# Merged attention, layer and routing stage: centred output projection, one product for rows and logits, a ring of four halves for the payload

### What does this kernel compute?

```python
    x = x + _L0_conv_ref(_gn(x), ...)
    t = _to_tokens(x)
    t = t + _L1_attn_ref(_ln_t(t), ...)
    t = t + _L1_ffn_ref(_ln_t(t), ...)
    x = _from_tokens(t, x)
...
        res = _local_rel_attention(x, Wq, bq, Wk, bk, Wv, bv, Wo, bo, rel_bias)
        xs = _layer_norm(x + res, ln1_g, ln1_b)
        res = jax.nn.relu(xs @ W_lin + b_lin)
        xs = _layer_norm(xs + res, ln2_g, ln2_b)
        return xs
...
        logits = xt @ Wr + br
        top_p, top_idx = jax.lax.top_k(jax.nn.softmax(logits, axis=-1), 2)
        weights = top_p / top_p.sum(axis=-1, keepdims=True)
        xn = (xt - mu) * jax.lax.rsqrt(var + LN_EPS)
```

### Which lines change?

The output projection's weights and bias are multiplied by `center` once at the start, so that "o" adds a centred result to tokens that are centred already, and the step C1 with its product, and the scaled copy `c1g`, are gone: ACT squares the tokens themselves (`square`), ahead of the exponentials; V1, LIN, C2, V2 and ADD move one beat earlier. The gain of the first norm goes into the linear layer's weights (`ling`) and into `join`; its bias into constants of C2. TURN and JUDGE become one ordinary product with the identity and the router's weights side by side (`both_w`, 136 columns), read out by ACT (rows) and then by DVE (logits); it stands 8 beats behind 7 + 4h up to half 10 and 7, 6 and 5 beats behind it for 11, 12 and from 13 on. Groups are five pairs (0, 1) to (8, 9) and six single halves. The payload is a ring of four halves; a lift waits for the halves that had the same two places. The last four halves' second row set is made on ACT (`lettered`), and in the last three halves `l_xs` and `l_z` are made on DVE. The expert weights are scaled on ACT at the end, and the folding products are spread over eight beats. On DVE `note` (`noted_at` before, `turned_at(t - 1)` now) moves from ahead of `soft` to behind `close`. The diff's pieces stand in the order rows of a group on POOL, products on PE, work on ACT, work on DVE.

```diff
-    C1, V1, LIN, C2, V2, ADD, TURN, JUDGE = 0, 1, 2, 3, 4, 5, 6, 8
+    V1, LIN, C2, V2, ADD = 0, 1, 2, 3, 4
+    LATE = NS - 3
-    PARTS = [(0,)] + [(2 * g - 1, 2 * g) for g in range(1, 7)] + [(h,) for h in range(13, NS)]
+    PARTS = [(h, h + 1) for h in range(0, 10, 2)] + [(h,) for h in range(10, NS)]
+    RING = 4
-    def sent_by(g):
-        return sum(16 * 2 * tiles(h) for h in range(g % 2, g, 2))
+    def sent_by(h):
+        return sum(16 * 2 * TPC for i in range(h - h % 2) if i // 2 % 2 == h // 2 % 2)
+    def turn_beat(h):
+        return 7 + US * h + (8 if h <= 10 else 7 if h == 11 else 6 if h == 12 else 5)
     def beat_of(g, what):
-        if g == GRP - 1:
-            return 7 + US * LAST + TURN + (2, 2, 3, 3, 4)[what]
-        return PARTS[g][-1] * US + 16 + what
+        last = PARTS[g][-1]
+        steps = (0, 1, 2, 3, 4) if last < 12 else (0, 1, 2, 2, 3) if last == 12 else (0, 0, 1, 1, 2)
+        return turn_beat(last) + 2 + steps[what]
+    SHARES = [4 if len(PARTS[g]) > 1 else 2 if PARTS[g][-1] < 13 else 1 for g in range(GRP)]
...
+                        if late(g):
+                            pool.wait_ge(lettered, sum(tiles(i) for i in range(g) if late(i)) + k - a + 1)
+                        else:
+                            nc.gpsimd.tensor_scalar(pay[1][:, k, 0:P], pay[0][:, k, 0:P], ...)
...
-                        last = pe.matmul(p_m[:], wo[:], OT[s % 2][:], start=True, stop=True)
+                        last = pe.matmul(p_m[:], woc[:], OT[s % 2][:], start=True, stop=True)
...
-                        for k in range(TPC):
-                            last = pe.transpose(p_s[:, 1, k * P:(k + 1) * P], tile(h, k), ident[:])
+                        for k in range(TPC):
+                            o = k % 2 * (P + EXPERTS)
+                            last = pe.matmul(p_s[:, 1 + k // 2, o:o + P + EXPERTS], tile(h, k), both_w[:],
+                                             start=True, stop=True)
-                    h = at(t, C1)
-                        pe.matmul(p_s[:, 0], center[:], tokens(h), start=True, stop=True).then_inc(centered1, 1)
...
+                        act.activation(sq1[:], tokens(h), ACT.Square).then_inc(squared1, 1)
-                        act.activation(sq1[:], p_s[:, 0], ACT.Square).then_inc(squared1, 1)
-                        act.activation(c1g[:], p_s[:, 0], ACT.Copy, scale=g1).then_inc(kept1, 1)
-                        if q == 0 and g >= 2:
-                            act.wait_ge(sent[g % 2], sent_by(g))
+                        if h >= RING:
+                            act.wait_ge(sent[a // NT], sent_by(h))
+                for e in range(EXPERTS):
+                    act.activation(ew.w1[:, e, :], ew.w1[:, e, :], ACT.Copy, scale=ew.lng[:, e:e + 1])
...
+                    if h is not None and h >= LATE:
+                        scale_first(h)
+                    if h >= LATE:
+                        dve.tensor_tensor(z[:], c2g[:], sq2[:], ALU.mult).then_inc(scaled2, 1)
-                    h = noted_at(t)
+                    h = turned_at(t - 1)
-                    dve.wait_ge(judged, h + 1)
+                    dve.wait_ge(lifted, h + 1)
-                for e in range(EXPERTS):
-                    dve.tensor_scalar(ew.w1[:, e, :], ew.w1[:, e, :], ew.lng[:, e:e + 1], None, ALU.mult)
```

More of the change, by code:

```diff
@@ L1121, in tiles, with home, ring @@
         return len(PARTS[g]) * TPC
+    def home(h):
+        return h % RING * TPC
+    def ring(g):
+        return slice(home(PARTS[g][0]), home(PARTS[g][0]) + tiles(g))
     def routed(g):
@@ L1361, in rows @@
[L1361 to L1373, removed]
@@ L1378, in send, with paid_by @@
+                def paid_by(g):
+                    return sum(tiles(i) * (1 if late(i) else 2) for i in range(g + 1))
+                def send(g, part):
+                    a, n = home(PARTS[g][0]), tiles(g)
                     if part == 0:
@@ L1704, in roots @@
                         act.activation(ex[:, 0:n], dif[:, 0:n], ACT.Exp).then_inc(power, 1)
+                        if late(g):
+                            a = home(PARTS[g][0])
+                            act.wait_ge(shifted, g + 1)
+                            act.wait_ge(rooted, g + 1)
+                            for k in range(a, a + n):
+                                act.activation(pay[1][:, k, 0:P], pay[0][:, k, 0:P], ACT.Identity,
+                                               scale=inv[:, 1, k:k + 1], bias=nb[:, k:k + 1]).then_inc(lettered, 1)
                 for x in due(-1):
@@ L1919, in _ @@
                 for t in range(BEATS):
-                    h = noted_at(t)
-                    if h is not None:
-                        note(h)
+                    h = at(t, LIN)
+                    if h is not None and h >= LATE:
+                        scale_first(h)
                     h = at(t, C2)
@@ L1930, in _ @@
                         close(h)
+                    h = turned_at(t - 1)
+                    if h is not None:
+                        note(h)
                     for x in due(t)[:1]:
@@ L1988, in _ @@
                    .then_inc(final, 1)
-                dve.wait_ge(folded, 1)
-                for e in range(EXPERTS):
-                    dve.tensor_scalar(ew.w1[:, e, :], ew.w1[:, e, :], ew.lng[:, e:e + 1], None, ALU.mult)\
-                       .then_inc(final, 1)
+                dve.wait_ge(folded, EXPERTS)
                 eb1 = ew.b1[:].rearrange("p e q -> p (e q)")
```

268 lines of the change are left out of this document (146 added, 122 removed).

### What does the profiler show before the change?

The page is one execution under the profiler, slowest core; times in us unless marked ns, Lnnn a source line. Parts: engine busy times, 40 slices in busy tenths (PEclk is TensorE's granted clock), DMA queues, the critical chain, the costliest instruction groups (busy, mean ns, idle before and its releaser), DMA issues. The chain is left out here.

```text
span 1481.3 us, 41520 instructions
## 1 busy us (share of the span) xinstructions
PE 1193.9 (81%) x13483; PEld 782.1 (53%) x13484; DVE 974.0 (66%) x2318; ACT 753.3 (51%) x1960; POOL 703.6 (48%) x842
## 2 busy tenths in 40 slices
PE   3982699999999987789887888887841699999974
PEld 1541344444444432355655555555530599999973
DVE  4996898888898732366777776767626244444435
ACT  1222555554555416367675665666410377777750
POOL 2000478787887850001144354454657355555550
PEclk9996699999999989699999998999755699999995
DMA  3000000000000012121112121221201122222218
GB/s 125 0 0 12 1 1 1 0 0 0 0 0 0 1 28 87 37 48 39 35 40 53 49 54 36 66 55 33 82 27 50 45 67 68 67 68 68 68 55 334
DMA packets 67555, 66.63 MB, mean 45 GB/s; under 512 B 13135, under 2 KB 57167, under 8 KB 67175
## 3 DMA queue, kind: packets, MB, share of 16 engines
q1 hardware_dynamic: 56679, 43.14, 10.8%
q0 software_dynamic: 8448, 17.58, 3.6%
q10 hardware_dynamic: 2304, 4.20, 0.7%
HBM read 29.93 MB, written 23.00 MB: 36 GB/s over the span
## 5 line engine op out<-in xcount | busy, mean ns | idle before, releaser
L1627 ACT ACTIVATE a_E<-a_E,a_nm 128x96 f32<-128x96 f32 x512 | 148.5, 364 | 117.8 <-DVE a_nm L1768 117.3
L2128 ACT ACTIVATE e_hT<-e_ph,e_b 128x128 f32<-128x128 f32 x544 | 155.5, 369 | 74.1 <-PE e_ph L2085 74.1
L441 POOL TENSOR_TENSOR s_pc<-s_wide,VP 128x512 f32<-128x512 f32 x112 | 143.0, 1277 | 74.8 <-ACT s_wide L520 68.8
L674 PE MATMUL s_pbc<-s_AT,s_sel 120*128 120x512 bf16 x400 | 134.2, 386 | 31.7 <-ACT s_wide L520 16.9
L432 POOL TENSOR_TENSOR s_acc<-s_acc,s_pb 128x512 f32<-128x512 f32 x112 | 142.3, 1270 | 22.0 <-DVE s_pb L603 21.5
L685 PE MATMUL s_pout<-s_pa,s_opT 128*128 128x512 f32 x288 | 151.5, 607 | 0.0
L2096 PE MATMUL e_py<-e_shared,e_hT 128*128 x1088 | 150.4, 281 | 1.1 <-ACT e_hT L2128 1.1
L2085 PE MATMUL e_ph<-e_xT,e_w1s 128*128 128x128 f32 x1088 | 147.7, 280 | 0.5 <-DVE e_w1s L2157 0.4
L1386 POOL DMA_INDIRECT slots<-m_pay,m_pos x128 | 128.2, 1002 | 38.8 <-issue 38.4
L2066 POOL DMA_INDIRECT picks<-e_yw,e_rows x136 | 134.3, 987 | 22.6 <-POOL e_tick L2064 21.0
L2085 PEld LDWEIGHTS e_ph<-e_xT,e_w1s 128*128 128x128 f32 x1088 | 134.6, 195 | 1.9 <-issue 0.9
(11 more groups left out here) (228 smaller groups left out, 2436.0 us busy)
## 6 DMA issues: line engine op xcount, KB each, us to landing
a_V<-a_VT SPq DMA_DIRECT2D x176, 68.0 KB
e_rows<-slots SPq DMA_DIRECT2D x136, 66.0 KB, 1.8
c_y<-picks SPq DMA_DIRECT2D x16, 512.0 KB, 5.6
X<-in_x SPq DMA_DIRECT2D x8, 512.0 KB, 8.1
out<-c_o ACTq DMA_DIRECT2D x16, 256.0 KB, 5.4
picks<-e_yw,e_rows POOLq DMA_INDIRECT x136, 2.3
e_w<-in_w SPq DMA_DIRECT2D x1, 2048.0 KB, 7.4
slots<-m_pay,m_pos POOLq DMA_INDIRECT x128
```

The costliest lines, as they stand in the source:

```text
L441: nc.gpsimd.tensor_tensor(prod_c[k][:].rearrange("p (a b) -> p a b", a=HALF), wide[k][:].rearrange("p (a b) -> p a b", a=HALF), window(n, ...
L674: pe.matmul(p_bc[bank_of["spread", t]][:], sel[:, t % 5, :], AT[j][:, t // 5, :], start=True, stop=True).then_inc(bc, 1)
L1627: act.activation(E[t % 2][:, o, :], E[t % 2][:, o, :], ACT.Exp, bias=nm[:, t % 2, o:o + 1]).then_inc(powered, 1)
L2128: ins = act.activation(hT[j % 2][:, q, :], p_h[j % 2][:, q * P:(q + 1) * P], ACT.Gelu, bias=b1[:, bass.ds(e, 1), q:q + 1].rearrange("p o h ...
```

### What were the times without the change?

| | us |
|---|---|
| median of 3 runs | 1475.63 (1475.12 to 1478.64) |
| the profiled execution | 1483.07 |
| its span, first to last instruction | 1481.3 |
| merged stage, first work to the last | 596.0 to 1157.5 |
| of it, beats up to the last softmax | 619.4 to 1040.2 |
| of it, the stretch behind the last softmax | 1040.2 to 1157.5 |
| experts and combine | 1157.5 to 1481.3 |
| PE, DVE, ACT, POOL busy over the span | 81%, 66%, 51%, 48% |

### Did it help?

Faster: a run takes 2.7% less time than it did.

The changed kernel takes 1436.79 us (median, 1433.08 to 1439.24) beside 1475.83 of the kernel before: a ratio of 0.9728, 95% interval 0.9702 to 0.9753. The forecast was 1445 with a range of 1425 to 1466. So 39 us went where 31 were expected.

What follows compares the result with a forecast made beforehand. PE was taken as the loop's nearest bound, a chain as the bound behind the last softmax. +2.7 − 4 − 29 = −30.3 gave 1453 us on the profiled execution, 1445 as median; range 1425 to 1466 at 80%.

Steps and rivals of the forecast that it cites:

- Start, +2.7: Stage start: five small products and DVE's copies ahead of the first projection add 2.7 us, bounds 1 and 4.
- Loop, −4: The 48 beats up to the last softmax: 13 us gained, 5 lost to groups, 4 to new waits; bounds −25 and +14.
- The upper bound: Loop term's worst case, +14 us: no gain by the beats, twice the price of the groups and waits.
- PE's 24 us: Loop: joint product and dropped C1 save PE 1.74 us a half, 24 us for 14 halves, mostly turning into idle time.
- Behind the last softmax, −29: Stretch from last softmax to stage end: 117.3 us falls to 88, 29 less; bounds −36 and −15.
- The walk along DVE's list: Behind the last softmax: DVE's steps summed in order, half 15's `o` at S+31.9, its row numbers done at S+69.7.
- The scatter of 3.80 us: Stage end: scatter at 1145.52 slowed while DVE scaled expert weights; ACT scales them now, 2.8 us of it in the sum.
- The port's price: Last three halves: DVE's `xs` and `z` might hold POOL through shared ports, tail 4 us longer, 1449 us.
- The experts, 0: Experts behind the merged stage: not touched, so only the stage's own length can change.
- PE's saving coming through: Rival: PE bounds nearly every beat, so the loop gives 24 us and not 4: 1425 us; 13%.
- The rival of `z`: Slower rival: POOL's `z` stands behind four scatters, 5.1 us each at 12 or 13 halves: 1506 to 1511; 7%.
- The condition of the ring doing nothing: Rival: halves 10 and 11 sent later than S+45, so both lifts wait as before: about 1475 us; 5%.

### Why was the prediction right, point by point?

*Start, +2.7.* From the load of ACT's table at the stage's start to the first softmax it was 23.4 us before (596.01 to 619.38) and 24.8 after (597.51 to 622.34): +1.5 (+1.9 in the second profiles), inside the bounds of 1 and 4. What hid the rest of the 2.7 was not looked at.

*Loop, −4.* This is the term that was mis-sized: −13 by the means, and in the first profile the loop (323.7) falls under the 325 that the prediction itself named as a sign of being wrong. The gains were taken as 2.15 per eight beats, 13 in all; the eight beats in the middle took 53.8 where 55.5 were forecast. From beat 14's softmax to the one of beat 52 the stretch went from 271.3 (mean of two) to 254.9 (mean of four), so 16.4. In the last 32 of these beats, which hold four pairs in either kernel, it is 2.8 per eight (57.6 to 54.8). The first six, where the kernel before routes half 0 alone and the changed one routes nothing yet, gave 5.2 (40.9 to 35.7): the two beats whose softmax stands behind half 0's `mark` and `place` took 7.0 and 8.7 us and take 5.6 each. The sum had counted the `choose` and `place` of the new single halves 10 and 11, and set at nothing those of half 0, which go. Of the 2.8, `note` is 0.8 to 1.5, as sized. C1's product, of which I gave 0.35 to its beat, is nothing measurable. The 1.3 to 2 per eight that are left are not settled: the merged product and its single reading (sized 0.6), the copy `c1g` that ACT no longer makes, and the new places of the routing steps were not run apart.

The losses were smaller too: behind that beat, where halves 10 and 11 are routed singly, the loop took 70.9 (mean of four) against 67.6, so 3.4, where 5 for the groups and 4 for new waits had been set. The upper bound does not follow from its own words: no gain, and twice the 9 of the groups and waits, is +18 and not +14.

The picture behind the term held in the main: PE's 24 us were not the loop's gain, and the run with C1's product put back shows that PE time on the busiest engine was worth about nothing in its beat. What failed is the rule that in the beats ended by DVE's routing PE's saving turns into idle time: in the beats of `place` PE's time counts nearly in full.

*Behind the last softmax, −29.* It was −32.4. The walk along DVE's list held: half 15's `o` at S+30.6 (31.9 expected), half 14's scatters from S+56.6 to S+68.4 (59 to 69), the last row numbers 5 us ahead of the sum at S+64.5 (69.7), the end at S+84.5 (84.8 before the 3 added for waits). No such addition was needed. POOL and not the last `place` sets the end, as the sum had it. The reason that I gave for the gain was less right than its size: the ring was named as what takes the waits away. Undone in the changed kernel it costs 8.4, and nearly alone in the kernel before, with 10.0 of the wait left, it gives nothing. The rest of the 32 is shared: `note` 3 (by putting it back; in the kernel before its move gave the tail nothing), the second row set on ACT 5 (by putting it back), and some 16 that no run tells apart: the late steps standing closer together, `xs` and `z` on DVE and the weights' scaling on ACT.

*The scatter of 3.80 us.* It is gone; DVE scales no weights there. The port's price, up to 4 us, came out near 1.6 in the first profile, if all of it is the port's. Beside `z` and `xs` of the late halves on DVE:

```profile
1030.39 1.16 DVE L1844 TENSOR_TENSOR l_z<-l_c2g,l_sq 128x512 f32<-128x512 f32 x1 [1.22 <-ACT l_sq L1702]
1031.00 0.87 POOL L1392 TENSOR_SCALAR m_pay<-m_pay,m_inv,m_nb 128x128 f32<-128x128 f32 x1
...
1037.67 1.02 POOL L1409 DMA_INDIRECT slots<-m_pay,m_pos  x1 [0.49 <-issue]
1037.81 0.69 DVE L1829 TENSOR_TENSOR l_xs<-XA,l_sq 128x512 f32<-128x512 f32 x1
...
1061.16 1.64 POOL L1409 DMA_INDIRECT slots<-m_pay,m_pos  x1 [0.30 <-issue]
1061.29 0.69 DVE L1829 TENSOR_TENSOR l_xs<-XA,l_sq 128x512 f32<-128x512 f32 x1
```

A row set of 0.87 where 0.44 is usual, a `z` of 1.16 where 0.69 is, and a scatter of 1.64 where 0.96 is: 0.43, 0.47 and 0.68 us. What the Trainium skill ("SBUF — State Buffer", section "Who interferes with whom") says of one port pair held for a whole instruction fits the first two of these rows. The scatter is not settled: the `xs` at 1037.81 lies wholly inside a scatter of 1.02, which is what the first scatter of every late half takes here. In the second profile no late `xs` or `z` behind the last softmax met a row set, and the scatters beside them took 0.96 to 1.08.

*The experts, 0.* They took 323.8 and 322.6 us in the two profiles of before, 325.7 and 327.4 in those of after, and 323.5 to 327.7 in the eight variants of after. About 2.5 us were lost there, by these few profiles; why is open. With the start at +1.5, the loop at −13 and the tail at −32.4 that makes some −41, against −39 by the medians: the loop and the tail both erred to the same side, and no two large errors cancel.

*The rivals.* PE's saving coming through would have been 1425; the run with C1's product speaks against it although the time lay nearer to it than to a loop without gain. The rival of `z` did not happen, but its room is less than one beat: one beat's delay of the sending brings it about at 5 us for each pair. The condition of the ring doing nothing did not come about: half 11's last scatter was sent by S+23.6, and half 14's lift came at S+42.1. Its price was wrong all the same: without the ring's effect the changed kernel is some 9 us slower and not back at 1475, for most of the time was saved by the edits beside it.

### What carries over to other kernels?

A wait that stands in the list with 31 us is the last of several chains, not the price of the resource it names (here the ring was worth 8.4 where it could be undone): before an edit that removes it, walk along the next chain, and expect its own edit to be worth the difference only. In a pipeline written beat by beat, what an instruction costs depends on whether the softmax of the next beat stands behind it in some engine's list: moving 1.5 us of statistics behind the softmax gave between a third and two thirds of the loop's gain, and 11 us of products in the beats of `place` cost 10, while 13 us of products in another beat cost nothing that could be measured. On an engine that both computes and issues transfers, the issues are work in order, and a step that arrives a beat late can put them in front of a computation that everybody waits for.

### What did the runs show that I had not expected?

The loop of one and the same kernel differs by 5 to 6 us between two profiles (323.7 and 329.5 after, 341.4 and 336.2 before), while its tail agrees within 0.5; single beats are longer then. In one of 8.05 us where the other profile has 5.54, PE stands still in the middle of its score products, and nothing that the profile shows ends it:

```profile
944.57 0.80 PE L1499 MATMUL a_ps<-e_shared,a_Q 32*32 32x96 f32 x47
947.05 0.40 PE L1499 MATMUL a_ps<-e_shared,a_Q 32*32 32x96 f32 x17 [1.68 <-issue]
```

The beat behind it ran at a granted clock of 0.76 where the other profile has 1.00. Every profile has such stops of over half a microsecond in its loop, 6.2 us in all in the first profile after and 6.6 in the second, so they explain a beat and not the difference, which stays open.

Half 14's second scatter came 1.8 to 2.2 us behind the end of its first (2.18 in eight, 2.22 and 1.80) in all ten profiles of the changed kernel and its variants, and in none of the four of the kernel before and its variants, with no wait in the trace that explains it. It lies in the list of POOL that sets the end.
